# Experts' output with tokens on partitions: h as the stationary operand, residual and bias added by matmuls, the norm reading PSUM

## The chip, the cores and the metric

One core of a Trainium2 chip runs the whole program. The metric is the time of one execution on the device, in microseconds. Matmuls run on TensorE (PE in the profile), elementwise work on VectorE (DVE), ScalarE (ACT) and GpSimd (POOL), and SyncE (SP) starts most transfers. Each engine takes its own instructions in order; semaphores hold one engine back for another.

## The reference

x has 8 images of 512 tokens and 128 features.

```
xn = layernorm(x)
u, v = split(silu(xn @ uv_w))                  # 128 features each
s  = (u * circular_conv(v, filter)) @ o_w      # filter: a small network of the position
rw = softmax(mean_tokens(xn) @ Wr + br)        # one row for each image; its best 2 of 8 experts
h  = gelu(xn @ W1[e] + b1[e])                  # 512 hidden features, for both chosen experts
out = sum_e weight[e] * (h @ W2[e] + b2[e])
y  = out + xn
g  = silu((y - mean(y)) / sqrt(var(y) + eps) * gamma + beta)
x + s * g
```

## The kernel before

The first part (to about 58 us) normalizes x image by image, transposes it on TensorE into xT with features on partitions, kept as a pair of fp32r tensors (xT_hi, xT_lo), projects it to u and v, and finds the two experts and weights of each image (router).

The main loop on TensorE runs over n = 0 to 63, eight steps an image: n = 8 b + i, where i counts 2 experts x 4 blocks of 128 hidden features. In step n it forms hidden(n + 2) (three fp32r products of 512 tokens, by `three`, lines 970 to 973, into H_PS), then expert_out(n). ScalarE applies gelu to hidden(n) into one of four slots of h_ring (L507); TensorE multiplies it with w2_s, the second weights already scaled by the expert's weight, and adds up eight products in OUT_PS (L1125). Here W2 is the stationary operand and h the moving one, so the output has features on partitions and 512 tokens in the free dimension. From image 5 on (SPLIT_FROM) the fp32 product is done as three fp32r products of high and low parts: ScalarE writes h_hi (L513), VectorE h_lo (h_lower, L740), and VectorE splits the scaled weights (w2_scale, L726 and L730).

After the eight steps of image b ScalarE adds the mixed bias b2_mix and copies the result to yT (experts_out, L521), TensorE turns it back in four transposes (transpose_y, L1173), VectorE normalizes x a second time (normalize_again, L707), adds the two (gate_sum, L923), takes the statistics (row_stats, L679 and L682), GpSimd forms the inverse root (gate_root, L577 and L578), VectorE normalizes (gate_norm, L935), GpSimd applies gamma and beta (gate_affine, L632 and L634), ScalarE takes the tanh (L536), and VectorE forms the result with s (result, L952, L955, L958).

Between the steps stands the convolution: products with the filter's spectrum (transform on TensorE, products on VectorE, L901 to L905, spectrum on GpSimd, L616 and L617), the inverse transform (transform_back, L1161, the odd part read by ScalarE, L529, the sum by VectorE, convolved, L912 to L916) and the output projection (mixed, L1185). The filter itself comes from a small network whose last layer runs inside the loop (layer_product, layer_variance, layer_root_back at n = 0, 2 and 4, with roots on GpSimd, L592, and a spread on VectorE, L771).

The places of all these in the loop are written out by hand. On TensorE they are lists of n (FORTH_AT for transform, BACK_AT for transform_back, YT_AT for transpose_y, S_AT for mixed). VectorE's and GpSimd's orders are tables of jobs with a place in units of n, sorted:

```python
    ("conv", 0): [23.6, 25.6, 27.6, 29.6, 43.9, 46.9, 51.9, 65],
    ("sum", 0): [15.5, 19.5, 26.3, 33.5, 42.1, 50.1, 58.1, 64.5],
    ("norm", 0): [16.7, 20.9, 27.8, 35, 43.3, 51.3, 59.3, 66],
```

PSUM has eight banks: 0 and 1 for hidden, 2 for OUT_PS, 3 for the inverse transform, 4 for s, 5 for the transposed output (YT_PS; before the loop also the small network's Q_PS), 6 and 7 for the spectra.

Of the kernel before, what the change touches and what calls it, by code (L numbers as in the profile page):

```python
# [38 lines left out]
ALU = mybir.AluOpType  # L39
# [6 lines left out]
P = 128  # L46
# [30 lines left out]
YT_AT = [15, 19, 26, 33, 41, 49, 57]  # L77
# [7 lines left out]
def in_order(at):  # L85
# [11 lines left out]
    ("sum", 0): [15.5, 19.5, 26.3, 33.5, 42.1, 50.1, 58.1, 64.5],  # L97
    ("norm", 0): [16.7, 20.9, 27.8, 35, 43.3, 51.3, 59.3, 66],
# [8 lines left out]
    ("root", 0): [15.8, 19.8, 26.6, 33.9, 42.2, 50.2, 58.2, 64.9],  # L107
    ("affine", 0): [16.9, 21, 28, 35.5, 43.5, 51.5, 59.5]})
# [39 lines left out]
def build(nc, x, uv_w, o_w, pos_w, ln_w, ln_b, fc_w, out_ln_w, out_ln_b, out_w,  # L148
          W1, b1, W2, b2, Wr, br, gamma, beta, t_fwd, t_inv, t_lag, t_c128, t_c32, out):
    with ExitStack() as ctx:  # L150
# [31 lines left out]
        NY = 3  # L182
        yT = sb("yT", [P, NY, S])
        yb = sb("yb", [P, 2, NT, D])
# [32 lines left out]
        b2_mix = sb("b2_mix", [P, B])  # L217
# [19 lines left out]
        c32 = yT[:].rearrange("p a s -> p (a s)")[0:R, 0:P + PW + P]  # L237
# [5 lines left out]
        y0, y1 = flat(yb[:, 0]), flat(yb[:, 1])  # L243
# [21 lines left out]
        OUT_PS, EO_PS = bank[2:4]  # L265
# [5 lines left out]
        Q_PS = YT_PS = bank[5]  # L271
# [38 lines left out]
        yT_done, y_ps, y_read = sem("yT_done"), sem("y_ps"), sem("y_read")  # L310
        rstd_done = sem("rstd_done")
        xn2_done, z_done, zg_done, th_done = sem("xn2_done"), sem("z_done"), sem("zg_done"), sem("th_done")
# [85 lines left out]
        def _(act_e):  # L398
# [117 lines left out]
            def experts_out(b):  # L516

                act_e.wait_ge(w2_mm, HT * (b + 1))
                if b >= NY:
                    act_e.wait_ge(y_ps, b - NY + 1)  # L520
                nc.scalar.activation(yT[:, b % NY], OUT_PS[:], ACT.Identity,  # L521
                                     bias=b2_mix[:, b:b + 1]).then_inc(yT_done, 1)

# [18 lines left out]
            for n in range(HT * B + 2):  # L542
# [6 lines left out]
                if n % HT == 1 and n >= HT:  # L549
                    experts_out(n // HT - 1)  # L550
# [15 lines left out]
        def _(pool):  # L566
# [77 lines left out]

            step(nc.gpsimd.memset(minus_half[:], -0.5))
            for b in range(STEPS):
                if b < B:
                    rows_root(b)
                if b == 3:
                    pool.wait_ge(uvw_hi_done, 1)  # L650
                    nc.gpsimd.tensor_tensor(uvw_lo[:], uvw, uvw_hi[:], ALU.subtract).then_inc(uvw_split, 1)
                if PROJECT_LAG + 1 <= b < PROJECT_LAG + 1 + GB:
                    fold(b - PROJECT_LAG - 1)
                if b == STEPS - 2:
                    w1_lower(0)
                if b - 1 in LAYER_AT:
                    layer_root(LAYER_AT.index(b - 1))
# [9 lines left out]
        def _(dve):  # L667
# [34 lines left out]

            def normalize_again(b):

                dve.wait_ge(x_in[b % NX], 16 * (B // NX + b // NX + 1))
                for t in range(NT):
                    last = nc.vector.tensor_scalar(yb[:, b % 2, t], x_ring[:, b % NX, t],  # L707
                                                   mv[:, b, t, 0:1], rstd[:, b, t:t + 1],
                                                   ALU.subtract, ALU.mult)
                last.then_inc(xn2_done, 1)  # L710
# [69 lines left out]
            def position_weights():  # L780
# [11 lines left out]
                                        mask4.rearrange("r (g j) -> r g j", g=RG), ALU.mult)  # L792
                nc.vector.tensor_scalar(same32[:], same, 1.0 / R, None, ALU.mult).then_inc(rpe_ready, 1)
# [53 lines left out]
            def router_picks():  # L847

                dve.wait_ge(pickT_ps, 1)
                nc.vector.tensor_copy(selT[:].rearrange("e q b -> e (q b)"),  # L850
                                      RT_PS[0:E, 64:64 + 3 * B]).then_inc(pickT_done, 1)
# [4 lines left out]
                nc.vector.tensor_copy(b2_mix[:], PICK_PS[:, o:o + B])  # L856
                nc.vector.tensor_copy(cw_all[:].rearrange("p j b -> p (j b)"),
                                      PICK_PS[:, o + B:o + 3 * B]).then_inc(sel_done, 1)
# [59 lines left out]
            def gate_sum(b):  # L918

                normalize_again(b)  # L920
                dve.wait_ge(y_ps, b + 1)
                dve.wait_ge(xn2_done, b + 1)
                nc.vector.tensor_tensor(yb[:, b % 2].rearrange("p t d -> p (t d)"), YT_PS[:],  # L923
                                        yb[:, b % 2].rearrange("p t d -> p (t d)"),
                                        ALU.add).then_inc(y_read, 1)
                dve.wait_ge(y_read, b + 1)
                if b >= 1:
                    dve.wait_ge(z_done, b)
                row_stats(yb[:, b % 2], ystats, ymv).then_inc(ystats_done, 1)
# [18 lines left out]
            def result(b):  # L948
# [8 lines left out]
                dve.wait_ge(s_read, b + 1)  # L957
                nc.vector.scalar_tensor_tensor(out=x_ring[:, b % NX], in0=w, scalar=0.5,  # L958
# [5 lines left out]
                    "sum": gate_sum, "norm": gate_norm, "affine": gate_affine, "result": result}  # L964
# [4 lines left out]
        def _(pe):  # L969
# [93 lines left out]
            def router_picks():  # L1063
# [13 lines left out]
                nc.tensor.matmul(PICK_PS[:, o:o + B], b2_sb[:], selT[:, 2], start=True, stop=True)  # L1077
# [163 lines left out]
```

## Time and profile before

| | us |
|---|---|
| median of 3 runs | 269.34 |
| the three runs | 268.58, 269.34, 271.22 |
| span of the profiled execution | 269.5 |
| busy: TensorE matmuls | 222.8 |
| busy: VectorE | 186.3 |
| busy: ScalarE | 112.6 |
| busy: GpSimd | 111.1 |
| mean granted clock of TensorE | 0.901 of 2.4 GHz |

The span is the time from the first to the last instruction of the execution that the profiler recorded; for that execution no other time is given. It stands 0.16 us above the median. Busy times add up what an engine did, whether anything waited for it or not. TensorE's clock is granted at one of two levels, 2.4 GHz (1.00) and 1.2 GHz (0.50).

### The profile page before, as it was taken

The page shows a single profiled execution, that of the slowest core. Times are in us where ns is not written, and L with a number is a line of the kernel's source. Part 1 is how long each engine was busy: PE and PEld are TensorE (multiplying, and loading weights), DVE is VectorE, ACT ScalarE, POOL GpSimd, SP SyncE. Part 2 cuts the span into 40 slices and gives each one's busy share as a digit, 9 for nine tenths or more (in the row PEclk, how much of TensorE's full clock was granted, in tenths as well). Part 3 has the DMA queues.
Part 4 walks back from the last instruction along what each step waited for, and adds up shares of the span by engine and source line. Part 5 has one row for each costly group of instructions (what it writes and reads, how often), then busy time and mean ns, then how long its engine had stood idle before and what let it go on. Part 6 is the DMA issues. An engine that isn't in the chain of part 4 may idle for free.

```text
span 269.5 us, 3165 instructions
## 1 busy us (share of the span) xinstructions
PE 222.8 (83%) x936; PEld 167.1 (62%) x936; DVE 186.3 (69%) x442; ACT 112.6 (42%) x196; POOL 111.1 (41%) x105
## 2 busy tenths in 40 slices
PE   0567889999499999996689999998678899599840
PEld 0347769876266867774557777776366778468630
DVE  2999973340801106999983984699998778978694
ACT  2226825758446143322052223420754393566500
POOL 1555642143932103496870232367546025402510
PEclk9999965758959999999799999999799999869985
DMA  8319300542652200202022104212054003010011
GB/s 208 90 54 335 161 2 0 155 120 71 202 189 78 78 2 1 76 0 70 10 77 78 39 4 116 78 39 79 0 152 124 0 8 111 0 31 9 0 39 39
DMA packets 25016, 19.72 MB, mean 73 GB/s; under 512 B 1368, under 2 KB 22528, under 8 KB 24616
## 3 DMA queue, kind: packets, MB, share of 16 engines
q1 hardware_dynamic: 24624, 19.23, 23.2%
q10 hardware_dynamic: 376, 0.30, 0.5%
q8 instruction: 7, 0.11, 0.2%
q14 instruction: 9, 0.07, 0.1%
HBM read 17.43 MB, written 2.10 MB: 72 GB/s over the span
## 4 chain that ended last, share of the span: by engine, by line
DVE 45%; PE 36%; POOL 7%; issue 6%; ACT 3%; DMA 1%; POOLq 0%; DVEq 0%; ACTq 0%
PE bank L971 6%; PE bank L1125 6%; DVE yb L707 6%; PE bank L973 6%; PE bank L972 6%; PE bank L1161 5%; DVE zb L935 4%; DVE pm_lo L740 4%; DVE xn L698 3%; PE bank L1050 3%; DVE ystats L679 2%; DVE stats L679 2%; DVE yb L923 2%; DVE prod L771 2%; DVE prod L901 2%
## 5 line engine op out<-in xcount | busy, mean ns | idle before, releaser
L507 ACT ACTIVATE h_ring<-bank,b_sel 128x512 f32<-128x512 f32 x64 | 43.8, 688 | 58.8 <-PE bank L973 58.2
L1125 PE MATMUL bank<-h_ring,w_s 128*128 128x512 f32 x80 | 42.4, 612 | 0.1
L624 POOL TENSOR_TENSOR w_lo<-w_raw,w_hi 128x512 fp32r<-128x512 f32 x16 | 22.0, 1394 | 42.7 <-ACT w_hi L461 42.7
L971 PE MATMUL bank<-xT_hi,w_hi 128*128 128x512 f32 x64 | 36.7, 573 | 2.3 <-ACT h_ring L507 2.2
L1161 PE MATMUL bank<-inv_sb,Y 128*128 128x256 f32 x128 | 31.0, 396 | 5.4 <-POOL Y L617 4.4
L971 PE MATMUL bank<-pm_hi,cs_hi 128*128 128x512 f32 x56 | 26.8, 478 | 9.1 <-DVE pm_lo L740 7.3
L1161 PEld LDWEIGHTS bank<-inv_sb,Y 128*128 128x128 f32 x128 | 25.2, 199 | 11.2 <-POOL Y L617 5.2
L973 PE MATMUL bank<-xT_hi,w_lo 128*128 128x512 f32 x64 | 27.1, 423 | 0.0
L972 PE MATMUL bank<-xT_lo,w_hi 128*128 128x512 f32 x64 | 27.0, 422 | 0.0
L616 POOL TENSOR_TENSOR Y<-prod 128x512 f32<-128x512 f32 x8 | 11.1, 1381 | 33.2 <-DVE prod L905 33.2
L740 DVE TENSOR_TENSOR pm_lo<-h_ring,pm_hi 128x512 fp32r<-128x512 f32 x24 | 21.6, 922 | 4.4 <-ACT pm_hi L513 4.3
L972 PE MATMUL bank<-pm_lo,cs_hi 128*128 128x512 f32 x56 | 22.7, 405 | 0.0
L973 PE MATMUL bank<-pm_hi,cs_lo 128*128 128x512 f32 x56 | 22.6, 403 | 0.0
L971 PEld LDWEIGHTS bank<-pm_hi,cs_hi 128*128 128x128 f32 x56 | 10.9, 195 | 17.7 <-issue 11.8
L577 POOL TENSOR_SCALAR root<-ymv 128x4 f32<-128x4 f32 x8 | 3.2, 402 | 40.7 <-DVE ymv L682 40.7
L901 DVE TENSOR_TENSOR prod<-bank,A_sb 128x512 f32<-128x512 f32 x8 | 5.4, 675 | 20.1 <-PE bank L973 20.1
L971 PEld LDWEIGHTS bank<-xT_hi,w_hi 128*128 128x128 f32 x64 | 13.2, 206 | 9.6 <-issue 4.6
L1125 PEld LDWEIGHTS bank<-h_ring,w_s 128*128 128x128 f32 x80 | 15.7, 197 | 4.2 <-issue 0.5
L983 PE MATMUL bank<-c,xn 128*128 128x128 f32 x32 | 7.5, 378 | 12.9 <-DVE xn L698 12.9
L707 DVE TENSOR_SCALAR yb<-x_ring,mv,rstd 128x128 f32<-128x128 f32 x32 | 17.9, 620 | 0.0
L529 ACT ACTIVATE O_sb<-bank 128x256 f32<-128x256 f32 x8 | 3.1, 386 | 33.5 <-PE bank L1161 33.5
L972 PEld LDWEIGHTS bank<-xT_lo,w_hi 128*128 128x128 f32 x64 | 13.3, 208 | 5.4 <-issue 4.1
(154 smaller groups left out, 489.2 us busy)
## 6 DMA issues: line engine op xcount, KB each, us to landing
x_ring<-in_L_attn_x SPq DMA_DIRECT2D x16, 256.0 KB, 3.1
w_raw<-in_L_ffn_W SPq DMA_DIRECT2D x16, 256.0 KB, 2.8
w_s<-in_L_ffn_W SPq DMA_DIRECT2D x16, 256.0 KB, 2.9
Y<-table_lag SPq DMA_DIRECT2D x1, 2048.0 KB, 9.4
out_dram<-x_ring SPq DMA_DIRECT2D x8, 256.0 KB, 2.3
inv_sb<-table_fwd SPq DMA_DIRECT2D x1, 1024.0 KB, 5.0
inv_sb<-table_inv SPq DMA_DIRECT2D x1, 1024.0 KB, 4.9
c<-table_c ACTq DMA_DIRECT2D x1, 202.0 KB, 2.8
```

Of the source, the lines that this page charges most:

```text
L507: nc.scalar.activation(h_ring[:, n % NH], H_PS[n % 2][:], ACT.Gelu, bias=b1_sel[:, c, j, b:b + 1]).then_inc(h_done, 1)
L616: nc.gpsimd.tensor_tensor(Y[:, q % KC, 0], prod[:, 0], prod[:, 2], ALU.subtract)
L624: nc.gpsimd.tensor_tensor(w1_lo[:, b % 2, j], w1_raw[:, j], w1_hi[:, b % 2, j], ALU.subtract).then_inc(w1_split, 1)
L679: last = nc.vector.bn_stats(st[:, t], src[:, t])
L707: last = nc.vector.tensor_scalar(yb[:, b % 2, t], x_ring[:, b % NX, t], mv[:, b, t, 0:1], rstd[:, b, t:t + 1], ALU.subtract, ALU.mult)
L740: nc.vector.tensor_tensor(h_lo[:, n % NH], h_ring[:, n % NH], h_hi[:, n % NH], ALU.subtract).then_inc(h_split, 1)
L901: nc.vector.tensor_tensor(prod[:, 0], v_re, a_re, ALU.mult)
L971: nc.tensor.matmul(out_ps, w_hi, m_hi, start=start, stop=False)
L972: nc.tensor.matmul(out_ps, w_hi, m_lo, start=False, stop=False)
L973: return nc.tensor.matmul(out_ps, w_lo, m_hi, start=False, stop=stop)
L1125: nc.tensor.matmul(OUT_PS[:], w2_s[:, b % 2, j, c], h_ring[:, n % NH], start=(i == 0), stop=(i == HT - 1)).then_inc(w2_mm, 1)
L1161: last = nc.tensor.matmul(EO_PS[:, ri * S // 2:(ri + 1) * S // 2], Y[:, kc, ri, b % GB], inv_sb[:, kc, ri], start=(kc == 0), stop=(kc == K ...
```

## The change

The experts' output is formed with tokens on partitions. For each tile h gives four stationary blocks of 128 tokens, and w2 (128 features) is the moving operand. Ahead of the eight tiles of an image, open_rows writes the mixed bias into the bank by one product with a selecting matrix, and adds xn (xT_hi and xT_lo as stationary operands) by eight products with an identity. The statistics and the norm of the gate read OUT_PS, which has two banks now (2 and 5). Gone are experts_out on ScalarE, transpose_y on TensorE, and normalize_again and the sum on VectorE. GpSimd builds the selecting matrix pick_b and the identity ident_r in the first part; the router forms b2_hl, the mixed bias of all images, as a pair of high and low rows. The jobs "stats" and "norm" stand at 8 b + 9.5 and 8 b + 11.3, root and affine on GpSimd at 8 b + 9.8 and 8 b + 11.5. The wait for the reloaded x moves to result. Some scratch tensors of the first part move from yT and yb to h_ring.

```diff
-    ("sum", 0): [15.5, 19.5, 26.3, 33.5, 42.1, 50.1, 58.1, 64.5],
-    ("norm", 0): [16.7, 20.9, 27.8, 35, 43.3, 51.3, 59.3, 66],
+    ("stats", 0): [HT * b + 9.5 for b in range(B - 1)] + [64.5],
+    ("norm", 0): [HT * b + 11.3 for b in range(B - 1)] + [66],
...
-    ("root", 0): [15.8, 19.8, 26.6, 33.9, 42.2, 50.2, 58.2, 64.9],
-    ("affine", 0): [16.9, 21, 28, 35.5, 43.5, 51.5, 59.5]})
+    ("root", 0): [HT * b + 9.8 for b in range(B - 1)] + [64.9],
+    ("affine", 0): [HT * b + 11.5 for b in range(B - 1)]})
...
-        OUT_PS, EO_PS = bank[2:4]
+        OUT_PS, EO_PS = [bank[2], bank[5]], bank[3]
...
+            def pick_rows():
+
+                pool.wait_ge(consts_in, 16)
+                step(nc.gpsimd.tensor_tensor(pick_col[:], ident[:, 0:B], ident[:, R:R + B], ALU.add))
+                nc.gpsimd.tensor_copy(pick_b[:], bcast(pick_col[:].unsqueeze(2), [P, B, P]))
+                nc.gpsimd.tensor_copy(ident_r[:], ident).then_inc(pick_ready, 1)
...
+                if b == 4:
+                    pick_rows()
...
+                nc.vector.memset(sel_hl[:], 0.0)
...
-                nc.vector.tensor_copy(selT[:].rearrange("e q b -> e (q b)"),
-                                      RT_PS[0:E, 64:64 + 3 * B]).then_inc(pickT_done, 1)
+                nc.vector.tensor_copy(selT[:].rearrange("e q b -> e (q b)"), RT_PS[0:E, 64:64 + 3 * B])
+                nc.vector.tensor_copy(sel_hl[:].rearrange("e (a r) -> e a r", r=R)[:, 0:2, 0:B],
+                                      bcast(RT_PS[0:E, 64 + 2 * B:64 + 3 * B].unsqueeze(1),
+                                            [E, 2, B])).then_inc(pickT_done, 1)
...
-                nc.vector.tensor_copy(b2_mix[:], PICK_PS[:, o:o + B])
...
+                step(nc.vector.tensor_copy(b2_hl[:], PICK_PS[:, o:o + D]))
+                nc.vector.tensor_tensor(b2_hl[R:2 * R], PICK_PS[R:2 * R, o:o + D], b2_hl[R:2 * R],
+                                        ALU.subtract).then_inc(b2_done, 1)
...
+            def gate_stats(b):
+
+                dve.wait_ge(w2_mm, HT * (b + 1))
                 if b >= 1:
                     dve.wait_ge(z_done, b)
-                row_stats(yb[:, b % 2], ystats, ymv).then_inc(ystats_done, 1)
+                row_stats(OUT_PS[b % 2][:].rearrange("p (t d) -> p t d", t=NT), ystats,
+                          ymv).then_inc(ystats_done, 1)
...
-                    last = nc.vector.tensor_scalar(zb[:, b % 2, t], yb[:, b % 2, t], ymv[:, t, 0:1],
-                                                   yrstd[:, t:t + 1], ALU.subtract, ALU.mult)
+                    last = nc.vector.tensor_scalar(zb[:, b % 2, t], OUT_PS[b % 2][:, t * P:(t + 1) * P],
+                                                   ymv[:, t, 0:1], yrstd[:, t:t + 1],
+                                                   ALU.subtract, ALU.mult)
...
+                dve.wait_ge(x_in[b % NX], 16 * (B // NX + b // NX + 1))
...
-                nc.tensor.matmul(PICK_PS[:, o:o + B], b2_sb[:], selT[:, 2], start=True, stop=True)
+                nc.tensor.matmul(PICK_PS[:, o:o + D], sel_hl[:], b2_sb[:], start=True, stop=True)
...
+            def open_rows(b):
+
+                if b == 0:
+                    pe.wait_ge(pick_ready, 1)
+                    pe.wait_ge(b2_done, 1)
+                if b >= 2:
+                    pe.wait_ge(z_done, b - 1)
+                nc.tensor.matmul(OUT_PS[b % 2][:].rearrange("p (t d) -> p t d", t=NT), pick_b[:, b],
+                                 bcast(b2_hl[:].unsqueeze(1), [P, NT, D]), start=True, stop=False)
+                for t in range(NT):
+                    rows = slice(t * P, (t + 1) * P)
+                    nc.tensor.matmul(OUT_PS[b % 2][:, rows], xT_hi[:, b, rows], ident_r[:],
+                                     start=False, stop=False)
+                    nc.tensor.matmul(OUT_PS[b % 2][:, rows], xT_lo[:, b, rows], ident_r[:],
+                                     start=False, stop=False)
...
                 if i == 0:
+                    open_rows(b)
                     pe.wait_ge(w2_scaled, b + 1)
-                    if b >= 1:
-                        pe.wait_ge(yT_done, b)
...
-                if b < SPLIT_FROM:
-                    nc.tensor.matmul(OUT_PS[:], w2_s[:, b % 2, j, c], h_ring[:, n % NH],
-                                     start=(i == 0), stop=(i == HT - 1)).then_inc(w2_mm, 1)
-                else:
+                if b >= SPLIT_FROM:
                     pe.wait_ge(h_split, n - HT * SPLIT_FROM + 1)
-                    three(OUT_PS[:], w2_hi[:, b % 2, j, c], w2_lo[:, b % 2, j, c],
-                          h_hi[:, n % NH], h_lo[:, n % NH],
-                          start=(i == 0), stop=(i == HT - 1)).then_inc(w2_mm, 1)
+                for t in range(NT):
+                    rows = slice(t * P, (t + 1) * P)
+                    closes = i == HT - 1 and t == NT - 1
+                    if b < SPLIT_FROM:
+                        last = nc.tensor.matmul(OUT_PS[b % 2][:, rows], h_ring[:, n % NH, rows],
+                                                w2_s[:, b % 2, j, c], start=False, stop=closes)
+                    else:
+                        last = three(OUT_PS[b % 2][:, rows], h_hi[:, n % NH, rows], h_lo[:, n % NH, rows],
+                                     w2_hi[:, b % 2, j, c], w2_lo[:, b % 2, j, c],
+                                     start=False, stop=closes)
+                last.then_inc(w2_mm, 1)
...
-            transform_back(B - 1, (0,))
-            transpose_y(B - 1)
-            transform_back(B - 1, (1,))
+            transform_back(B - 1)
             mixed(B - 1)
```

## Rows read from the trace of the kernel before

**Rows 1.** Windows: busy time of each engine with instructions, granted clock, DMA

```profile
130.20:140.10 9.90, 8.76 (x26) 5.96 (x27) 9.10 (x15) 3.89 (x7) 7.46 (x7) 0.83 0.10 28
140.10:182.00 41.90, 41.88 (x184) 31.45 (x184) 29.68 (x61) 11.66 (x19) 15.10 (x14) 1.00 0.22 63
182.00:194.30 12.30, 9.53 (x31) 5.77 (x30) 12.26 (x18) 4.16 (x8) 8.87 (x7) 0.92 0.14 43
194.30:253.60 59.30, 50.99 (x219) 40.15 (x220) 48.76 (x100) 32.92 (x55) 21.36 (x16) 0.93 0.17 49
```

The columns after the length are TensorE's products and its weight loads, VectorE, ScalarE and GpSimd.

**Rows 2.** Timeline, TensorE: start, length, operation, idle time before and what ended it

```profile
130.20 5.41 PE L1161 MATMUL bank<-inv_sb,Y 128*128 128x256 f32 x16 [4.36 <-POOL Y L617]
...
140.12 3.69 PE L1161 MATMUL bank<-inv_sb,Y 128*128 128x256 f32 x16 [1.04 <-DVE conv L913]
...
182.71 0.50 PE L971 MATMUL bank<-pm_hi,cs_hi 128*128 128x512 f32 x1 [0.68 <-DVE prod L902]
...
190.85 0.50 PE L971 MATMUL bank<-xT_hi,w_hi 128*128 128x512 f32 x1 [2.00 <-ACT h_ring L507]
```

**Rows 3.** Chain that ended last: start, time on the chain, what

```profile
50.22 0.11 PE bank L972
...
56.80 0.21 PE bank L972
...
118.53 4.22 DVE yb L707 x4
...
145.36 0.89 PE bank L1185 x8
...
146.48 0.23 PE bank L972
...
146.95 0.86 PE bank L1125 x2
147.81 0.44 PE bank L1173 x4
148.24 3.46 PE bank L1161 x16
...
199.62 1.04 DVE yb L707 x4
```

L972 at 50.22 and 56.80 is a step of the value projection (128 columns), at 146.48 one of hidden (512 columns).

**Rows 4.** Groups by line and form: busy us, mean ns, idle before

```profile
L624 POOL TENSOR_TENSOR w_lo<-w_raw,w_hi 128x512 fp32r<-128x512 f32 x16 | 22.0, 1394 | 42.7 <-ACT w_hi L461 42.7
...
L707 DVE TENSOR_SCALAR yb<-x_ring,mv,rstd 128x128 f32<-128x128 f32 x32 | 17.9, 620 | 0.0
...
L935 DVE TENSOR_SCALAR zb<-yb,ymv,yrstd 128x128 f32<-128x128 f32 x32 | 13.8, 492 | 2.9 <-POOL yrstd L578 2.8
...
L923 DVE TENSOR_TENSOR yb<-bank,yb 128x512 f32<-128x512 f32 x8 | 5.5, 692 | 2.2 <-PE bank L1173 1.5
```

**Rows 5.** Timeline of VectorE and GpSimd near 117 us

```profile
117.26 0.68 DVE L904 TENSOR_TENSOR prod<-bank,A_sb 128x512 f32<-128x512 f32 x1
...
117.64 1.29 POOL L634 TENSOR_TENSOR zb<-zb,bet 128x512 f32<-128x512 f32 x1
```

**Rows 6.** Timeline of the tail, ScalarE and VectorE

```profile
257.69 0.38 ACT L529 ACTIVATE O_sb<-bank 128x256 f32<-128x256 f32 x1 [2.62 <-PE bank L1161]
...
259.73 0.39 DVE L912 TENSOR_TENSOR conv<-bank,O_sb 128x256 f32<-128x256 f32 x1
...
261.29 1.11 DVE L935 TENSOR_SCALAR zb<-yb,ymv,yrstd 128x128 f32<-128x128 f32 x4
```

**Rows 7.** Timeline of GpSimd in the first part

```profile
25.06 0.23 POOL L577 TENSOR_SCALAR root<-mv 128x4 f32<-128x4 f32 x1 [2.25 <-DVE mv L682]
```

**Rows 8.** Windows of low granted clock, columns as in the first group

```profile
35.40:48.50 13.10, 12.74 (x49) 11.32 (x48) 6.63 (x27) 6.37 (x12) 4.48 (x5) 0.50 0.01 2
52.60:62.40 9.80, 9.49 (x30) 7.38 (x30) 3.91 (x12) 4.87 (x8) 4.11 (x3) 0.50 0.53 149
...
233.20:240.00 6.80, 6.09 (x14) 4.42 (x15) 5.79 (x10) 3.37 (x6) 0.02 (x1) 0.50 0.00 1
```

More of the change, by code:

```diff
@@ L76 @@
 BACK_AT = [22, 24, 26, 28, 42, 45, 50, 63]
-YT_AT = [15, 19, 26, 33, 41, 49, 57]
 S_AT = [25, 28, 31, 35, 45, 49, 58, 63]
@@ L181, in build @@
         conv = sb("conv", [P, S])
-        NY = 3
-        yT = sb("yT", [P, NY, S])
-        yb = sb("yb", [P, 2, NT, D])
+        b2_hl = sb("b2_hl", [P, D], F32R)
+        pick_b = sb("pick_b", [P, B, P], F32R)
+        ident_r = sb("ident_r", [P, P], F32R)
+        pick_col = sb("pick_col", [P, B])
+        sel_hl = sb("sel_hl", [E, P])
         zb = sb("zb", [P, 2, NT, D])
@@ L236, in build @@
         b1_sb = conv[0:E, :]
-        c32 = yT[:].rearrange("p a s -> p (a s)")[0:R, 0:P + PW + P]
+        c32 = h_ring[0:R, 2, 0:P + PW + P]
         act, sq = flat(zb[:, 0])[:, 0:PW], flat(zb[:, 0])[:, PW:2 * PW]
@@ L242, in build @@
         ow_v = th[:, 1]
-        y0, y1 = flat(yb[:, 0]), flat(yb[:, 1])
+        y0, y1 = h_ring[:, 0], h_ring[:, 1]
         fcow, rep = y0[0:R, 0:L * R + D], c32[:, 0:P]
@@ L270, in build @@
         R_PS = S_PS = bank[4]
-        Q_PS = YT_PS = bank[5]
+        Q_PS = bank[5]
         RT_PS, PICK_PS = bank[0:2]
@@ L309, in build @@
             sem("h_ps"), sem("h_done"), sem("h_hi_done"), sem("h_split"), sem("w2_mm"))
-        yT_done, y_ps, y_read = sem("yT_done"), sem("y_ps"), sem("y_read")
+        pick_ready, b2_done = sem("pick_ready"), sem("b2_done")
         rstd_done = sem("rstd_done")
-        xn2_done, z_done, zg_done, th_done = sem("xn2_done"), sem("z_done"), sem("zg_done"), sem("th_done")
+        z_done, zg_done, th_done = sem("z_done"), sem("zg_done"), sem("th_done")
         s_ps, s_read, res_done = sem("s_ps"), sem("s_read"), sem("res_done")
@@ L514, in gelu @@
                                          bias=b1_sel[:, c, j, b:b + 1]).then_inc(h_hi_done, 1)
[L516 to L522, printed above, removed]
             def odd_part(b):
@@ L548, in _ @@
                     cs_upper()
-                if n % HT == 1 and n >= HT:
-                    experts_out(n // HT - 1)
                 if n - 2 == PRODUCT_AT:
@@ L701, in normalize @@
                 last.then_inc(xn_done, 1)
[L703 to L710, printed above, removed]
             def w2_scale(b):
@@ L963, in _ @@
                     "h": h_lower, "products": products, "conv": convolved, "split": split_fold,
-                    "sum": gate_sum, "norm": gate_norm, "affine": gate_affine, "result": result}
+                    "stats": gate_stats, "norm": gate_norm, "affine": gate_affine, "result": result}
             for what, n in DVE_JOBS:
@@ L1150, in transform, with transform_back @@
                     last.then_inc(done, 1)
-            def transform_back(b, parts=(0, 1)):
+            def transform_back(b):
                 pe.wait_ge(Y_done, KC * (b // GB + 1))
@@ L1158, in transform_back @@
                     pe.wait_ge(eo_read, b)
-                for ri in parts:
+                for ri in range(2):
                     for kc in range(KC):
@@ L1163, in transform_back @@
                                                 start=(kc == 0), stop=(kc == KC - 1))
-                if parts[-1] == 1:
-                    last.then_inc(eo_ps, 1)
-            def transpose_y(b):
-                pe.wait_ge(yT_done, b + 1)
-                if b >= 1:
-                    pe.wait_ge(y_read, b)
-                for t in range(NT):
-                    last = nc.tensor.transpose(YT_PS[:, t * P:(t + 1) * P],
-                                               yT[:, b % NY, t * P:(t + 1) * P], ident)
-                last.then_inc(y_ps, 1)
+                last.then_inc(eo_ps, 1)
             def mixed(b):
```

17 lines of the change are left out of this document (4 added, 13 removed).

## The prediction

> **What bounds the kernel now.** I read three views in this order. First the windows of the main loop [rows 1], cut where the work changes: the reader should compare the time that TensorE was busy with the length of each stage, and look at the granted clock. From 140.1 to 182 us TensorE is busy 41.88 of 41.90 us at 1.00: work added there is paid in full. In the other stages it is not full: from 194.3 to 253.6 it is busy 50.99 of 59.3 us, at a mean clock of 0.93. Then TensorE's long waits [rows 2]: 4.36 us for a product on GpSimd, 1.04 us for VectorE's convolution, 0.68 us for a VectorE read, 2.00 us for a gelu that stood behind a tanh. All four lead back to VectorE, which is busy 9.10 of 9.90 us and 12.26 of 12.30 us in the stages of the last three. Last the chain that ended last, for the price of one step of each kind [rows 3]. So the two engines take turns as the bound, and the change takes work from one and gives work to the other. The end, after 253.6 us, is a chain of small VectorE and GpSimd steps.
>
> **Prices on TensorE.** An fp32r product with 512 moving columns steps at 0.23 us; one with 128 columns at 0.11 us at full clock and 0.21 us at the low one; the experts' fp32 product 0.86 us; eight fp32 passes of 128 columns (the output projection) 0.89 us; the four transposes 0.44 us; one image's inverse transform 3.46 us [rows 3]. Hence:
> - Experts of images 0 to 4: h becomes the stationary operand, so 4 blocks x 2 fp32 passes, exactly the shape of the output projection: 0.89 for 0.86 us, +0.03 us for each of 40 tiles.
> - Experts of images 5 to 7: three products of 512 columns (0.69 us) become twelve of 128. The value projection early in the kernel has this shape: 12 x 0.11 = 1.33 us. +0.64 us for each of 24 tiles, 15.4 us in all.
> - Residual and bias: one product of 512 columns and eight of 128, 0.23 + 8 x 0.11 = 1.12 us an image, 9.0 us in all. Removed: 8 x 0.44 = 3.5 us of transposes.
>
> TensorE gets 22 us of work more. The Trainium skill (TensorE: Matmul & The Clock Gate, section "Back-to-back issue gap") gives about 81 ns for a load and a product of 128 columns in a stream. By it a split tile would cost about 0.97 us, and the 24 tiles about 8.7 us less than I count. The rows of this shape are at 0.11 us, so I stay with those.
>
> **Prices on VectorE.** Gone are the second normalization of x and the sum: 17.9 + 5.5 us [rows 4]. Their cost depends on company: the same four instructions took 1.04 us alone and 4.22 us beside GpSimd's work [rows 3]. The norm of the gate has the same form (492 ns mean, 13.8 us, [rows 4]); it now reads PSUM. A PSUM read of 512 columns took 0.68 us while GpSimd ran a 1.29 us product [rows 5], no more than without, so I expect some 1.1 us for four instead of up to 2, and the statistics unchanged. The nearest row of a PSUM read is 0.39 us for 256 columns [rows 6]; 128 should lie between 0.2 and 0.35 us. ScalarE loses one activation an image, which frees nothing on the path. The Trainium skill (VectorE: DVE Perf Modes, section "Rules for kernel authors") speaks against this: results of matmuls are read at the 1x rate from PSUM, and are worth a copy to SBUF if many operations follow. By it the four reads would cost about 0.3 us more in the tail, and the sum would be 0.3 us higher.
>
> **The sum, stage by stage** (shift against the trace).
> - Before 58 us: +0.9. GpSimd builds the selecting matrix and an identity after the fourth image's root. No such copy is in the trace; 1152 elements at the rate of its products (1.39 us for 512, [rows 4]) bound it at 3.1 us, one source instead of two at half. The next root began after a wait of 2.25 us [rows 7], so up to 1 us is exposed, and VectorE may be held meanwhile. A zeroing and a copy on VectorE, and a wider bias product, add some 0.4 us on the router's path. The two copies behind the router's results fit in a gap. Bounds 0.3 and 2.
> - 58 to 74.2: the first image's nine residual and bias products stand ahead of the position network's variance, whose chain (TensorE, GpSimd, VectorE) ends this stage: 1.12 us at full clock, 2.1 at the low one, which is granted until 62.4 us [rows 8]. I take 1.6, +0.1 for the tiles: +1.7, sum +2.6.
> - 74.2 to 130.2: TensorE gets 2 x 1.12 - 2 x 0.44 + 18 x 0.03 = +1.9. The 4.36 us wait ends with VectorE's last filter products, which stood behind both sums and norms. Image 0's jobs now lie ahead of the first filter product, for which VectorE waits anyway, and image 1's are shorter. What stays: two products (0.68 each) and two on GpSimd (1.39 each), 4.1 us, against two tiles of TensorE, 2 x 1.55 = 3.1: wait 1.0. Net -1.5, sum +1.1.
> - 130.2 to 140.1: without the wait the clock doesn't fall (0.83 in this stage, 1.6 us lost); the wait of 1.04 goes; the residual of image 3 costs 1.12. -1.5, sum -0.4.
> - 140.1 to 182: TensorE is the bound: 1.12 - 0.88 + 12 x 0.03, +0.6, sum +0.2.
> - 182 to 194.3: TensorE's own work is 12 x 0.23 + 3 x 1.56 + 0.69 + 1.12 = 9.3 us. VectorE is some 5 us ahead of its old place (a second normalization beside GpSimd as in [rows 3], the sum, half a norm), so the waits of 0.68 and 2.00 and the one for the scaled weights go. -3.0, sum -2.8.
> - 194.3 to 253.6: the work was 24 x 0.69 + 21 x 0.69 + 3 x 3.46 + 3 x 0.89 + 3 x 0.44 = 45.5 us; 13.8 us were waits and low clock. It becomes 24 x 1.33 + 21 x 0.69 + 3 x 3.46 + 3 x 0.89 + 2 x 1.12 = 61.7 us. VectorE's 48.8 us shrink by 6, so TensorE is the bound. A tile step now lasts 2.0 instead of 1.4 us, so gelu and split of the next tile have longer; I leave 2 us of waits, around the first scaled weights. +4.4, sum +1.6.
> - Tail: before, the norm of image 7 began 7.7 us after the last inverse transform had begun, behind the sum. Now statistics and root run under that transform, but the convolution's last step still stands ahead of the norm in VectorE's order. Counted from the rows [rows 6]: transform and read of the odd part 4.5 less 0.44 for the transposes, convolution 1.6, then 8.2 us as before: 13.8 instead of 15.9. -2.1, sum -0.5.
>
> The span becomes 269.0 us. The profiled execution's span of 269.5 lies 0.16 above the median of the three runs, so the forecast is 268.8 us.
>
> **The waits that the change adds.** The statistics wait on the last tile of their image, and split products and filter products are queued behind; TensorE has passed that tile before any product that the next VectorE job needs, so it costs nothing as long as TensorE isn't late. The residual products wait for the norm two images back; it is a whole image old by then. The wait for the reloaded x moves to the result; that is later than before, so it costs nothing either.
>
> **Rivals.**
> - *TensorE's waits stay on top of its longer work* (17%). For it: VectorE, ScalarE, GpSimd and TensorE take their steps in fixed orders, and the 13.8 us in the last long stage came from such orders, not from VectorE's load alone. Against it: each tile leaves 0.64 us more. If half of them stay, +4.9: 273.7 us, slower; with all 280. It decides when more than 5.5 us of waits are left there.
> - *The clock stays low in the split tiles* (11%). From 35.4 to 48.5 us TensorE was busy 12.74 of 13.1 us and the granted clock was 0.50 all the time [rows 8]. The work there was three products of 512 columns and twelve of 128, over and over: the mix of the new split tiles. From 233.2 to 240 the clock was 0.50 after a wait, and came back under 512-column products alone. Against it: a fall needs a long wait first, and those should go. At the low clock a tile costs 3 x 0.43 + 12 x 0.21 = 3.8 instead of 2.0 us; eight tiles are 14 us: 283 us.
> - *The relief doesn't reach the chain* (6%): the jobs at new places queue behind TensorE's tiles and the waits of [rows 2] stay, 6 to 9 us: 276 us. That is the change not doing what it says.
> - *More is recovered* (18%): no waits in the last stage (-2), 0.3 before the loop (-0.6), the first residual under a wait for gelu (-0.6): 265.6 us.
> - *The loads of h are hidden* (2%): a 128-column product at a quarter of 0.23 us makes a split tile 0.7 us; VectorE's order then bounds the last stage, about 261 us. The two rows at 0.11 and 0.21 us speak against it: they scale with the clock, loads included. The rule on 81 ns above would lie between.
>
> **Chances.** 46% for the forecast, whose own range is 266 to 272. A measurement of this kernel tells 1% from no change, 266.6 to 272.0. Faster: 18 + 2 = 20%. Same: 46%. Slower: 17 + 11 + 6 = 34%. The range of 265 to 277 leaves out the clock case (most of 11%), the hidden loads, the far ends of the first rival and of the fourth: some 18%.
>
> **What would show it.** Right: split tiles spaced 1.33 us with products at 0.11 us; the wait before the first inverse transform near 1 us; the clock at 1.00 from 80 to 255 us; the norm's group near 0.28 us an instruction beside GpSimd; TensorE busy in the last long stage for 60 us or more. Wrong: a stretch of low clock after 190 us, split tiles at 3.8 us, waits of TensorE for the split of h above 5 us in sum, or a loop that starts over 2 us later.

## The result, and the profile after

The changed kernel takes 278.32 us (median of 4 runs, 274.46 to 282.15), the kernel before 270.14 beside it. The ratio is 1.024, 95% interval 1.013 to 1.036. The forecast was 268.8, the range 265 to 277. The kernel before alone ran from 268.1 to 279.9 us with the place of the low clock (single executions of 530.6 us, and of 464.8 us for the changed kernel, stand apart), so ratios come from undisturbed executions, and stages are read from traces.

The profiled execution took 282.15 us, its span is 280.3. Windows of the changed kernel, in the columns of [rows 1]; they are cut at the same events as there (the first and second inverse transform, the first split tile, the last inverse transform), and the last two lie inside the third:

```profile
134.35:145.12 10.77, 10.77 (x47) 9.21 (x48) 7.62 (x18) 3.20 (x6) 4.26 (x6) 0.73 0.04 11
145.12:196.70 51.58, 51.58 (x317) 46.24 (x315) 30.22 (x58) 15.57 (x26) 22.96 (x19) 1.00 0.22 65
196.70:266.36 69.66, 67.28 (x444) 61.99 (x443) 42.14 (x88) 31.78 (x53) 18.40 (x16) 0.93 0.15 42
201.70:211.70 10.00, 10.00 (x36) 8.90 (x36) 3.82 (x15) 1.26 (x2) 4.14 (x4) 0.50 0.51 153
212.00:266.36 54.36, 54.36 (x391) 50.72 (x389) 33.39 (x69) 27.81 (x46) 11.31 (x10) 1.00 0.07 20
```

The third window is the one to look at. Before it lasted 59.30 us [rows 1]; the forecast made it 63.7; it lasted 69.66. TensorE is busy in all but 2.4 us of it, yet the fourth window shows why busy doesn't mean work done: for 10.0 us, from five microseconds after the first split tile, the granted clock is 0.50, 1.2 GHz (the whole low stretch is 10.2 us, from 201.7 to 211.9). Behind it the clock is 1.00, and TensorE doesn't idle for the rest of the stage.

The waits of TensorE, from its timeline, which answer to [rows 2]:

```profile
134.35 2.08 PE L1176 MATMUL bank<-inv_sb,Y 128*128 128x256 f32 x4 [2.90 <-POOL Y L607]
...
201.34 0.30 PE L966 MATMUL bank<-cs_hi,pm_hi 128*128 128x128 f32 x1 [2.38 <-DVE pm_lo L730]
...
272.02 1.16 PE L1189 MATMUL bank<-ow_sb,uT 128*128 128x128 f32 x8 [1.99 <-DVE uT L912]
```

The waits of 1.04, 0.68 and 2.00 us of [rows 2] are gone, the one of 4.36 is 2.90. The new one stands before the second split tile. The split tiles around it, from the same timeline (the first of the three products of each block of tokens):

```profile
196.70 0.28 PE L966 MATMUL bank<-cs_hi,pm_hi 128*128 128x128 f32 x1
...
197.03 0.28 PE L966 MATMUL bank<-cs_hi,pm_hi 128*128 128x128 f32 x1
...
198.04 0.45 PE L966 MATMUL bank<-xT_hi,w_hi 128*128 128x512 f32 x1
...
202.31 0.41 PE L966 MATMUL bank<-cs_hi,pm_hi 128*128 128x128 f32 x1
...
202.95 0.41 PE L966 MATMUL bank<-cs_hi,pm_hi 128*128 128x128 f32 x1
```

Three products take 0.33 us (197.03 less 196.70) and a tile 1.34 (198.04 less 196.70), as forecast. Behind the wait three take 0.64 (202.95 less 202.31), the price of [rows 3] at the low clock.

What VectorE did while TensorE waited, with GpSimd's splitting of first weights beside it:

```profile
195.77 0.68 DVE L730 TENSOR_TENSOR pm_lo<-h_ring,pm_hi 128x512 fp32r<-128x512 f32 x1
196.38 0.68 DVE L946 SCALAR_TENSOR_TENSOR th<-th,zb 128x512 f32<-128x512 f32 x1
197.09 0.69 DVE L949 TENSOR_TENSOR th<-bank,th 128x512 f32<-128x512 f32 x1
197.81 1.70 DVE L953 SCALAR_TENSOR_TENSOR x_ring<-th,x_ring 128x512 f32<-128x512 f32 x1
199.44 2.35 DVE L730 TENSOR_TENSOR pm_lo<-h_ring,pm_hi 128x512 fp32r<-128x512 f32 x2
...
197.69 2.95 POOL L614 TENSOR_TENSOR w_lo<-w_raw,w_hi 128x512 fp32r<-128x512 f32 x2 [3.05 <-ACT w_hi L461]
```

The low part of h for step 40 is ready at 196.4. Then the result of image 3, three instructions that nobody waits for, stands in the order ahead of the low part for step 41; its last instruction took 1.70 us beside GpSimd's, in place of 0.69, and the low part for step 41 took 1.75 of the 2.35 us of its row, in place of 0.68. It ended at 201.2 us, and TensorE went on at 201.3.

Groups by line and form, which answer to [rows 4]:

```profile
L1140 PE MATMUL bank<-w_s,h_ring 128*128 128x128 f32 x320 | 43.2, 279 | 0.0
...
L1123 PE MATMUL bank<-ident_r,xT_lo 128*128 128x128 f32 x32 | 7.6, 276 | 0.0
...
L928 DVE TENSOR_SCALAR zb<-bank,ymv,yrstd 128x128 f32<-128x128 f32 x32 | 10.9, 402 | 2.8 <-POOL yrstd L568 2.8
```

The norm fell from 492 to 402 ns an instruction. (The means of matmuls here hold the overlap of products in a stream; the spacing above is their price.) Why it fell shows where GpSimd works beside it. First the kernel before, where the norm reads SBUF:

```profile
183.77 3.07 DVE L935 TENSOR_SCALAR zb<-yb,ymv,yrstd 128x128 f32<-128x128 f32 x4
183.93 1.32 POOL L616 TENSOR_TENSOR Y<-prod 128x512 f32<-128x512 f32 x1 [1.00 <-DVE prod L905]
...
L935 DVE TENSOR_SCALAR zb<-yb,ymv,yrstd x32: 334/341/1329, 113.1 to 262.1; 128x128 f32<-128x128 f32 x32
```

Then the changed kernel, where it reads PSUM:

```profile
186.21 1.27 POOL L606 TENSOR_TENSOR Y<-prod 128x512 f32<-128x512 f32 x1
186.27 1.37 DVE L928 TENSOR_SCALAR zb<-bank,ymv,yrstd 128x128 f32<-128x128 f32 x4 [1.33 <-POOL yrstd L568]
...
L928 DVE TENSOR_SCALAR zb<-bank,ymv,yrstd x32: 399/402/410, 88.4 to 272.8; 128x128 f32<-128x128 f32 x32
```

The last line of each gives the shortest, median and longest of the 32 instructions in ns. From SBUF one took 0.34 us in most cases and up to 1.33 beside GpSimd; from PSUM each took 0.40, beside GpSimd too. The tail, from the timelines of TensorE and VectorE, beside [rows 6]:

```profile
266.36 3.67 PE L1176 MATMUL bank<-inv_sb,Y 128*128 128x256 f32 x16
...
270.48 0.42 DVE L908 TENSOR_TENSOR conv<-bank,O_sb 128x256 f32<-128x256 f32 x1 [2.61 <-ACT O_sb L521]
...
271.88 1.36 DVE L928 TENSOR_SCALAR zb<-bank,ymv,yrstd 128x128 f32<-128x128 f32 x4
```

From 266.36 to the end of the span it is 13.9 us; forecast 13.8, before 15.9.

### The profile page after: what moved, and what is told of

It is laid out like the page before. It is cut to its first block, busy times and chain, and to the rows that moved or that the text cites. A ratio compares the mean times of both kernels' runs of the same rounds, so it can differ in the third digit from the quotient of the medians.

```text
span 280.3 us, 4101 instructions
## 1 busy us (share of the span) xinstructions
PE 246.1 (88%) x1432; PEld 218.5 (78%) x1432; DVE 157.3 (56%) x405; ACT 108.4 (39%) x188; POOL 107.3 (38%) x108
## 4 chain that ended last, share of the span: by engine, by line
PE 74%; DVE 13%; POOL 5%; issue 4%; DMA 1%; ACT 1%; DVEq 0%; POOLq 0%
PE bank L966 14%; PE bank L968 14%; PE bank L967 14%; PE bank L1176 12%; PE bank L1140 9%; PE bank L1045 3%; PE bank L1189 2%; DVE xn L697 2%; DVE prod L761 2%; POOL w_lo L614 2%; DVE stats L678 1%; DMA x_ring<-in_L_attn_x 1%; PE bank L978 1%; PE bank L1123 1%; POOL Y L606 1%
## 5 line engine op out<-in xcount | busy, mean ns | idle before, releaser
L1140 PEld LDWEIGHTS bank<-w_s,h_ring 128*128 128x128 f32 x320 | 42.4, 195 | 3.1
L1140 PE MATMUL bank<-w_s,h_ring 128*128 128x128 f32 x320 | 43.2, 279 | 0.0
L966 PE MATMUL bank<-cs_hi,pm_hi 128*128 128x128 f32 x96 | 26.3, 274 | 2.4 <-DVE pm_lo L730 2.4
L967 PE MATMUL bank<-cs_lo,pm_hi 128*128 128x128 f32 x96 | 27.4, 285 | 0.0
L968 PE MATMUL bank<-cs_hi,pm_lo 128*128 128x128 f32 x96 | 27.4, 285 | 0.0
L966 PEld LDWEIGHTS bank<-cs_hi,pm_hi 128*128 128x128 f32 x96 | 19.3, 201 | 3.7 <-issue 2.8
L967 PEld LDWEIGHTS bank<-cs_lo,pm_hi 128*128 128x128 f32 x96 | 19.3, 201 | 0.9
L968 PEld LDWEIGHTS bank<-cs_hi,pm_lo 128*128 128x128 f32 x96 | 19.4, 202 | 0.0
L978 PEld LDWEIGHTS bank<-c,xn 128*128 128x128 f32 x32 | 5.7, 215 | 13.8 <-DVE xn L697 13.8
L513 ACT ACTIVATE pm_hi<-bank,b_sel 128x512 fp32r<-128x512 f32 x24 | 16.4, 682 | 0.0
```

Of the source, the lines that this page charges most:

```text
L513: nc.scalar.activation(h_hi[:, n % NH], H_PS[n % 2][:], ACT.Gelu, bias=b1_sel[:, c, j, b:b + 1]).then_inc(h_hi_done, 1)
L966: nc.tensor.matmul(out_ps, w_hi, m_hi, start=start, stop=False)
L967: nc.tensor.matmul(out_ps, w_hi, m_lo, start=False, stop=False)
L968: return nc.tensor.matmul(out_ps, w_lo, m_hi, start=False, stop=stop)
L978: last = nc.tensor.transpose(T_PS[b % NR][:, t * P:(t + 1) * P], xn[:, b % 2, t], ident)
L1140: last = nc.tensor.matmul(OUT_PS[b % 2][:, rows], h_ring[:, n % NH, rows], w2_s[:, b % 2, j, c], start=False, stop=closes)
```

## The experiments

After the trace I had two theories. *Work*: the split tiles' 15.4 us and the 9.0 us of residual are TensorE's load, and the time went there. *Clock*: the work was priced right, and the time beyond the forecast is the one wait and the low clock behind it. The changed kernel itself was run once more first.

> The changed kernel once more, for a second trace and more times. If the loss is TensorE's added work on its path (work theory), the time is 274 to 279 us with little dependence on the clock, and the last split tiles are spaced about 2.0 us with the hidden product. If a low granted clock makes a large part of it (clock theory), the times spread by several us in step with the mean clock, and the trace has again a stretch at 0.50 that begins after 190 us, though at another place. If the first part is to blame (first-part theory), the first hidden product begins 4 us later than in the kernel before, again at 62 us; if that was only how the clock fell in one execution, it begins at 58 to 60 us.

It took 280.0 us (ratio 1.024, interval 1.010 to 1.038), and its trace has the same wait of 2.38 us and a low stretch from 198.9 to 209.2 us:

```profile
198.94:209.19 10.25, 9.41 (x34) 8.61 (x35) 5.03 (x16) 1.27 (x2) 3.52 (x5) 0.50 0.61 180
```

So the loss repeats, and so does its place. The single times go with the mean clock (274.67 us at 0.930, 277.52 at 0.924, 280.2 at 0.900), as the clock theory has it, though it expected the stretch elsewhere. hidden(0) began at 61.0 us, between the two figures of the first-part theory.

**Fp32 in all images, new and old layout.**

```diff
-SPLIT_FROM = 5
+SPLIT_FROM = 8
```

> The changed kernel with SPLIT_FROM = 8: images 5 to 7 also use the fp32 product, eight passes of 128 columns a tile, instead of twelve fp32r ones; the second gelu of ScalarE and the split on VectorE go. Work theory: a tile costs 0.89 instead of 1.33 us, 24 tiles 10.6 us, so TensorE's path shortens by 8 to 10 us, to 268 to 270 us. Clock theory: fp32 passes ran at clock 1.00 all through 83 to 133 us, so the low stretch at the tiles of images 5 to 7 goes too, and the time is 263 to 267 us. Neither: it stays above 274 us.

> The kernel before with SPLIT_FROM = 8, the control for the run above: fp32 product of 512 columns (0.86 us) instead of three fp32r ones (0.69 us) for 24 tiles, +4.1 us of TensorE, while VectorE loses 24 splits and the split of the weights (some 25 us). If VectorE bounded the last long stage of the kernel before, as I took it, the time falls to 264 to 268 us; if the orders of the engines did, it stays at 269 to 272 us.

The new layout took 259.7 us (ratio to the kernel before 0.963, 0.956 to 0.970), below what either theory expected; the old one took 263.3 (four runs, 258.6 to 264.1), just below the 264 to 268 expected. From hidden(0) to the end their traces show 202.6 and 201.6 us, against 211.5 in the kernel before and 217.4 in e1. So without split tiles the layouts are equal, and the split costs both of them. Windows of e2, from its first tile of image 5 to the last inverse transform:

```profile
191.98:243.35 51.37, 51.37 (x347) 47.29 (x347) 18.96 (x57) 19.05 (x31) 16.39 (x16) 1.00 0.20 57
```

No wait and no low clock. The 18 us less than e1's 69.2 in this stage are more than the work, 24 x (1.33 - 0.89) = 10.6 us. This alone doesn't say what the other 7 are.

**No residual.** The eight products of xn with the identity are left out (the output lacks xn).

```diff
-                for t in range(NT):
-                    rows = slice(t * P, (t + 1) * P)
-                    nc.tensor.matmul(OUT_PS[b % 2][:, rows], xT_hi[:, b, rows], ident_r[:],
-                                     start=False, stop=False)
-                    nc.tensor.matmul(OUT_PS[b % 2][:, rows], xT_lo[:, b, rows], ident_r[:],
-                                     start=False, stop=False)
```

> The changed kernel without the eight products an image that add xn to the bank (so y lacks its xn). Work theory: TensorE loses 8 x 0.89 = 7.1 us, and where it is the bound (all but the first image and the start of the stages) the time falls by 5 to 7 us, to 271 to 273 us. Clock theory: the time falls by less than 4 us or not clearly, as it is set by where the clock falls.

268.5 us, lower than the 271 to 273 of the work theory, and a larger fall than the clock theory allowed. The loop, from hidden(0) to the end, is 208.3 us, 9.1 shorter than e1's. The products by their row are 8 x 0.89 = 7.1 us. There is also less low clock: behind the first split tiles 6.8 us, all of it work, where e1 had 9.4 us of work in its low stretch, which at half speed is 1.3 us; and e1's low stretch of 3.4 us from 79.5 us on is absent, another 1.7. Against that, the wait before the second split tile is still there, 2.5 us, and one of 0.6 us for a gelu is new. That makes 9.4 us for the 9.1 measured, so the residual costs what it was counted at, to within some 0.3 us.

**One job moved.** This tells the two theories apart: nothing changes but VectorE's order.

```diff
-    ("result", 0): [26.7, 29.5, 32.4, 39.7, 48.5, 56, 63.5, 70],
+    ("result", 0): [26.7, 29.5, 32.4, 41.3, 48.5, 56, 63.5, 70],
```

> The changed kernel with one place changed: the result of image 3 moves on VectorE from 39.7 to 41.3, behind the low parts of h for steps 40 to 42, so that TensorE no longer has to wait 2.4 us for step 41's split. Theory A (TensorE's clock falls because of this wait, and then stays low through the split tiles because their mix of 512- and 128-column products doesn't bring it back): the long wait at step 41 goes, the clock stays at 1.00 through steps 41 to 47, and the loop shortens by the wait (2.4 us) and by half of the 10 us of low clock (5 us): about 272 us. Theory B (the price is TensorE's added work and the clock falls in the split mix anyway, wait or no wait): the low stretch stays, and the time falls by at most 2 us. Theory C: only the place of the wait moves, and the time stays at 278.

270.0 us (12 runs, 266.9 to 276.0; ratio to the kernel before 0.996, 0.991 to 1.001): 8 to 10 us less than the medians of the changed kernel, and 7.6 less from fastest to fastest (274.46 and 266.88). Windows of e5, cut at the events of the first fence, the last one over the place of the old low stretch:

```profile
131.03:140.56 9.53, 9.53 (x47) 8.28 (x48) 7.61 (x18) 3.21 (x6) 4.25 (x6) 0.82 0.06 19
140.56:192.12 51.56, 51.56 (x317) 46.24 (x315) 30.24 (x58) 15.59 (x26) 23.00 (x19) 1.00 0.21 64
192.12:254.23 62.11, 62.11 (x443) 57.93 (x443) 42.49 (x88) 31.81 (x53) 19.08 (x16) 1.00 0.17 48
196.50:206.50 10.00, 10.00 (x67) 9.18 (x67) 8.61 (x23) 5.14 (x9) 4.81 (x4) 1.00 0.65 183
```

VectorE's timeline at the same place:

```profile
191.19 2.05 DVE L730 TENSOR_TENSOR pm_lo<-h_ring,pm_hi 128x512 fp32r<-128x512 f32 x3
193.16 1.78 DVE L946 SCALAR_TENSOR_TENSOR th<-th,zb 128x512 f32<-128x512 f32 x1
```

Three low parts of h now stand ahead of the result, which takes its slow turn beside GpSimd while nobody waits. The last stage is 62.11 us long, all of it work at full clock; the forecast's work was 61.7. Theory B and C are out. Between this stage of e1 (69.24 us) and of e5 there are 7.1 us. The wait is 2.38, and 9.4 of the low stretch's 10.2 us lie behind it, which at half speed is 4.7: 7.1 together.

**One split image.** 

```diff
-SPLIT_FROM = 5
+SPLIT_FROM = 7
```

> The changed kernel with SPLIT_FROM = 7 in the place of 5: images 5 and 6 are multiplied in fp32, only image 7 by three fp32r products. With fp32 everywhere it took 259.7 us, with three split images 278 us. If each split image costs the same (6 us), this is 265.7 us. If most of the cost is the fall of the clock at the first split tiles and the stretch in which it doesn't come back (Theory A), it depends on whether a wait still meets the first split tiles: 263.5 us if not (8 x 0.45 us of TensorE's work more), 269 us if the clock is at 0.50 over the eight tiles.

262.9 us (four runs, 260.0 to 265.7; ratio 0.969, 0.956 to 0.981, so its time alone doesn't decide between 263.5 and 265.7). The trace does: there is no wait for the split and no low clock between 135.5 and 254 us. From hidden(40) to the last inverse transform it is 59.9 us, against 56.4 in e2 and 67.1 in e5: 3.5 us for 8 split tiles, 10.8 for 24, that is 0.45 a tile both times, and 1.33 - 0.89 = 0.44 was priced.

**The wait by itself.** e7 is e2 with a wait put in, e9 is e5 with the same wait, e10 is e7 unchanged. (The pause stands at 40.1 in VectorE's order in e7 and e10, at 40.9 in e9.)

```diff
+            def pause(_):
+
+                dve.wait_ge(h_ps, 44)
+                for k in range(2):
+                    step(row_stats(xn[:, k], stats, mv[:, k]))
+                nc.vector.tensor_copy(mv[:, 0, 0:1, 0:1], mv[:, 1, 0:1, 0:1]).then_inc(paused, 1)
...
                 pe.wait_ge(h_done, n + 1)
+                if n == 41:
+                    pe.wait_ge(paused, 1)
```

> The changed kernel with fp32 everywhere (SPLIT_FROM = 8) and one wait put in: at step 41 TensorE waits for two idle rounds of statistics on VectorE, some 2.5 us. It tells what the same wait costs where only 512-column products and fp32 products of 128 columns follow. Theory A: the clock falls for one stretch of 3 to 4 us and comes back; cost 2.5 us of wait and 1.5 to 2 us of clock, 263.5 us. If a wait costs as much here as in the changed kernel (10 us of low clock), it is the wait and not the split mix that keeps the clock down: 267 us. If the clock doesn't fall at all: 262 us.

> The kernel of e5 (no wait, no fall of the clock at the first split tiles) with the wait of e7 put in at step 41: TensorE waits 3 us for idle statistics on VectorE, and split tiles follow. In e7's profile the same wait cost its own 3 us and the clock stayed at 1.00. Theory A (the wait lowers the clock only together with the split mix, which then keeps it low): the clock falls for some 10 us and the time is 270 + 3 + 5 = 278 us. Theory D (a wait of 3 us at this place doesn't lower it; in the changed kernel it fell for another reason): 273 us and 1.00 until the tail.

> e7 once more, unchanged, to see whether its clock stays at 1.00 behind the wait each time. Its four times spread from 262.5 to 268.2 us. If the clock never falls behind the wait, the profile shows 1.00 from 197 to 250 us again, and the spread comes from the first 80 us. If it falls in some executions, the profile may show 3 to 4 us at 0.50 behind the wait.

Medians of four runs: e7 265.2 (262.5 to 268.2) and e10 261.8 (261.1 to 263.8), against 259.7 without the wait; e9 276.2 (274.3 to 277.7) against 270.0. From hidden(40) to the last inverse transform the traces give 59.6 and 60.9 against 56.4, and 74.6 against 67.1. Windows of each behind the wait, first e7:

```profile
197.00:200.00 3.00, 2.97 (x21) 2.84 (x22) 1.49 (x10) 0.69 (x1) 1.27 (x2) 1.00 0.67 200
...
200.00:250.00 50.00, 50.00 (x329) 45.88 (x328) 19.48 (x57) 16.80 (x27) 13.53 (x14) 1.00 0.13 36
```

Then e10:

```profile
196.30:199.70 3.40, 2.73 (x11) 2.57 (x12) 1.86 (x14) 0.00 (x0) 1.26 (x2) 0.51 0.75 219
...
200.00:250.00 50.00, 50.00 (x333) 46.00 (x332) 19.20 (x56) 17.49 (x28) 12.61 (x12) 1.00 0.10 31
```

Then e9, the whole stage and the stretch in it:

```profile
191.90:261.56 69.66, 66.73 (x444) 61.72 (x443) 42.76 (x105) 31.84 (x53) 17.95 (x16) 0.93 0.15 43
196.00:206.20 10.20, 9.04 (x33) 8.30 (x34) 7.29 (x26) 1.26 (x2) 3.01 (x4) 0.50 0.39 111
```

With fp32 tiles behind it, a wait of 2.97 us cost itself alone once (e7), and once 3.4 us of low clock besides (e10). With split tiles behind it, the wait of 2.93 us went with 10.2 us of low clock, of which 9.0 lie behind it (it ended at 197.2 us): 2.93 + 4.5 = 7.4 of the 7.5 us by which e9's stage is longer than e5's. The stage is 69.66 us long again; that this is the changed kernel's length to the hundredth is chance. e7's Theory A expected a fall each time and was wrong there: a wait of 3 us can pass without one. e9's Theory A held.

**The old layout with the same job moved.** The same edit of "result" in the kernel before.

> The kernel before with the same one place changed as in e5: the result of image 3 at 41.3 in the place of 39.7 on VectorE. Theory 1 (the old order of jobs cost the old layout as much as the new one): the 1.5 us wait for the split of h before step 41 goes, and with it part of the low clock behind it, 3 us less, about 267 us; then the new layout in the same order (e5, 270.0) costs 3 us. Theory 2 (the old layout has its waits at other places, 2.9 us at the longest): under 1 us, 270 us, and the two layouts are equal once the new one is in order.

271.4 us (ratio 0.999, 0.994 to 1.003): Theory 2, with 270 expected. TensorE's waits in its trace (us in total, times, the longest):

```profile
PE bank L971 <- DVE pm_lo L740: 8.4, 5, 3.2
PE bank L1161 <- POOL Y L617: 4.3, 1, 4.3
PE bank L1185 <- DVE uT L916: 3.6, 1, 3.6
```

It still waits five times for the low parts of h, 7.3 us in the kernel before. The old layout has many small causes there; the new one had a single one. The low stretches that go with the longest of these waits, two in e8 (the waits end at 209.9 and 235.8 us), then one in the kernel before (the wait ends at 233.9):

```profile
211.36:214.78 3.42, 3.42 (x10) 2.70 (x9) 1.88 (x4) 0.00 (x0) 0.00 (x0) 0.50 0.00 0
235.26:238.67 3.41, 2.88 (x7) 1.89 (x7) 3.38 (x7) 1.65 (x3) 0.00 (x0) 0.50 0.00 0
...
233.25:240.07 6.82, 6.16 (x14) 4.49 (x15) 5.81 (x10) 3.44 (x6) 0.00 (x0) 0.50 0.00 1
```

Waits of 2.9 to 3.2 us ahead of split tiles of 512 columns went with 3.4 or 6.8 us of low clock, those of 2.4 to 2.9 us ahead of split tiles of 128 columns with 10.2 us, in three traces of three (the changed kernel, e1, e9), and with 6.8 without the residual (e4).

## Why the prediction was wrong

The range missed by 1.3 us and the forecast by 9.5. By its own steps, as shifts against the trace of before. e5 is the changed kernel without its one wait:

| event | forecast | changed kernel | e5 |
|---|---|---|---|
| hidden(0), before 57.96 | +0.9 | +4.2 | -3.0 |
| first inverse transform, before 130.2 | +1.1 | +4.2 | +0.8 |
| second, before 140.1 | -0.4 | +5.0 | +0.4 |
| first split tile, before 194.3 | -2.8 | +2.4 | -2.2 |
| last inverse transform, before 253.6 | +1.6 | +12.8 | +0.6 |
| end of the span, before 269.5 | -0.5 | +10.8 | -1.3 |

- **The step that failed is 194.3 to 253.6.** Its work was right (61.7 forecast, 62.1 in e5), and so nearly was its wait: "I leave 2 us of waits, around the first scaled weights", where it was 2.38 us. What failed is that these 2 us were priced as 2 us, while the rest of the 13.8 us "waits and low clock" of before was taken as gone, so that the low clock behind the wait stood at nothing. The wait was followed by 10.2 us at half the clock, 5.1 us of time. The forecast had 61.7 + 2.0 = 63.7 us for the stage; 62.1 + 2.4 + 5.1 = 69.6 explains the 69.66 that came. Nor was the wait where it was expected: it was for a low part of h, not for scaled weights. In the profiled execution the stage holds 6.0 of the 11.3 us between the forecast's shift and the measured one; 3.3 were there at hidden(0), and 1.9 came between it and the first split tile.
- **Rival 2 was the right mechanism at a wrong size.** I priced eight tiles at the low clock at 14 us; the clock stayed down for 10 us of work and cost 5. The price of one step at that clock held: 3.84 us (203.59 to 207.43 us) for 3.8. Its condition was named ("a fall needs a long wait first, and those should go") and then weighed at 11%, though the forecast itself left such a wait at that very place. And the condition itself goes further than the rows: in the kernel before the clock fell also at 52.3 us, with no wait of TensorE above 0.26 us since it had risen at 48.9; in between ran projections and the router's small products, of 8 to 16 columns.

```profile
48.93:52.34 3.41, 3.15 (x29) 2.88 (x28) 0.17 (x1) 2.50 (x7) 0.00 (x0) 1.00 0.66 193
...
50.85 1.06 PE L1074 MATMUL bank<-selT,conv 8*128 8x16 f32 x8 [0.26 <-DVE selT L850]
```

The order was there to be read in VectorE's timeline of the kernel before, where the same result of image 3 stands ahead of the same split:

```profile
195.55 0.69 DVE L958 SCALAR_TENSOR_TENSOR x_ring<-th,x_ring 128x512 f32<-128x512 f32 x1
196.16 3.45 DVE L740 TENSOR_TENSOR pm_lo<-h_ring,pm_hi 128x512 fp32r<-128x512 f32 x2
```

I read the stage by VectorE's sum, 48.8 us, and not by its order at the first split tiles.
- **Before 58 us**: forecast +0.9. In nine traces of the new layout hidden(0) began between 54.7 and 62.2 us, in three of the old one between 56.4 and 60.7. The spread comes with the clock's low stretches, and 0.9 can't be seen in it. The profiled execution of the changed kernel began 4.2 us late; e1 began 3.0 late, and the old layout began 2.8 late in e3, so this belongs to the spread as far as the traces show.
- **58 to 140.1**: the shift from the start came out (+0.8 at 130.2, +0.4 at 140.1 in e5; in six traces of the new layout, e2, e5, e6, e7, e9 and e10, the first inverse transform began between 130.8 and 131.3 us), but this is luck in part, since terms missed both ways. At 74.2 us, where the position network's wait ended before, the forecast stood at +2.6; in those six traces it ended between 74.2 and 75.7, +0.0 to +1.5. Then the wait for GpSimd's product was 2.9 us, not 1.0. And e5 owes its +0.8 to an early start: from hidden(0) to there it took 76.0 us, before 72.2, with 15 us of low clock in it for 11. Behind the wait the clock still fell (0.82 in that stage), so 130.2 to 140.1 gave back 0.4 us, not 1.5.
- **140.1 to 194.3**: forecast -2.4 together, -2.6 in e5. All three waits went.
- **Prices**: 128-column products at 0.11 us, the fp32 tile at 0.89 (198.69 to 199.58 us in e7), the residual and the tail (13.9 for 13.8) held. The norm of four took 1.36 us from PSUM and 1.11 from SBUF [rows 6], so the sign of 0.28 us an instruction didn't come (402 ns, spaced 0.34), while "no more than without" GpSimd did; the Trainium skill's rule on PSUM reads (VectorE: DVE Perf Modes, section "Rules for kernel authors"), weighed in the prediction at +0.3, is right here by +0.25. Its 81 ns for a load and a product of 128 columns (TensorE: Matmul & The Clock Gate, section "Back-to-back issue gap") doesn't show in this stream of fp32r products: 0.11 us.

What stays open: why the clock fell behind the wait in e10 and not in e7, the same program, and what part of the ten-microsecond low stretch in the split tiles is owed to their 128-column products. That the old layout's stretches were 3.4 and 6.8 us long points to the products, but there VectorE, the waits and the inverse transforms differ too, so it isn't shown. A split tile with 512 moving columns in the new layout couldn't be had, since W2 has 128 features, and so wasn't tried.

The change as it stands costs 2.4%; with one job moved it costs nothing and brings nothing. What gains is the fp32 product in all images: 259.7 us, 3.7% less than before, the lowest median here. That gain isn't the layout's: the old layout with the same edit took 258.6 us in its fastest execution, the new one 259.3, and their loops differ by 1.0 us.

## What to carry to other kernels

Where work moves onto TensorE, read the other engines' order at the first tile of each new kind, not their sums: instructions that nobody waits for, ahead of one that TensorE waits for, cost 2.4 us here and 5 more through the clock. Price a wait with what runs behind it: the same 3 us cost 3.2 and 4.5 us ahead of fp32 tiles, and 7.5 ahead of the split mix. And when a split into cheaper passes was won with wide moving operands, price it again before the operands are swapped: three fp32r products were 0.69 us against 0.86 for fp32 with 512 columns, and are 1.33 against 0.89 with 128.

## What the hardware showed that was not expected

- At the low clock TensorE was busy without a gap (10.00 of 10.00 us) in the split mix, and the clock stayed at 0.50; behind the same wait 512-column and fp32 products had it back after 3.4 us (e10). In the changed kernel and in e9 it returned while an inverse transform of fp32 products ran, which had begun 4.5 and 2.6 us before.
- The time of the same kernel went with its mean granted clock: 268.1 us at 0.939 and 279.9 at 0.888, for the kernel before.
- VectorE's scalar_tensor_tensor of 512 columns took 0.69 us alone and 1.70 beside GpSimd's split of weights. The norm of 128 columns took 0.40 us an instruction from PSUM, with and without GpSimd beside it, and 0.34 alone but up to 1.33 beside GpSimd from SBUF.
